# Reordering the pieces of a software-pipelined step on four engines, with the first attention and the last layer's end rebuilt

## The chip, the cores and the metric

The program runs on the 8 cores of one Trainium2 chip. Every core works alone on its own share of the tokens; nothing is exchanged between cores. The metric is the device time of one execution in microseconds, that of the slowest core.

## The reference, cut to what matters

The input is x of 4 sequences x 512 tokens x 128 features.

```python
x = layernorm(x + attn(x, Wq, Wk, Wv, Wo))   # 16 heads of 8, 4 key heads; each token sees its last 23
                                             # tokens and every 23rd token further back
y = x
for i in range(6):
    t = shift_tokens(y)                      # half of the features come from the token before
    q, k, v = split(t @ Wqkv[i], 3)          # 16 heads of 64
    q = rotary(l2norm(q) * q_scale[i]); k = rotary_inverse(l2norm(k) * k_scale[i])
    o = softmax(8 * q k^T, over the own window of 32 tokens and the one before) @ v
    y = o @ Wo[i] + y
    t = layernorm(shift_tokens(y)) * g[i] + b[i]
    a, gate = split(t @ W1[i] + b1[i], 2)
    y = (a * gelu(gate)) @ W2[i] + b2[i] + y
x = layernorm(x + y)
```

## The kernel before

Two cores share a sequence. A core holds 384 tokens, features on the 128 partitions, cut into 3 chunks of 128 tokens. Weights come from HBM layer by layer, one layer ahead, over the queue of SyncE (SP).

The first attention (`operands_a`, `scores_a`, `turn_a`, `mix_a`) goes over 12 blocks of 32 queries. Scores are made for two blocks at a time. VectorE takes the row maximum and subtracts it (`shift_a`), ScalarE takes the exponentials, four per block, each also summing its row (`exps_a`), TensorE transposes the four results through an identity (`turn_a`), ScalarE copies the transposed block to bf16 (`keep_turned`), VectorE makes the rounding remainder (`lower_turned`), and TensorE multiplies by the values two blocks later (`mix_a`). The layer norm behind it runs chunk by chunk between the blocks (`norm_a`).

The six layers are a loop of 72 units: unit n is one layer, one chunk and one quad of four heads, so a chunk is 4 units and a layer 12. All engines run the loop `for step in STEPS`, and each engine's own list in that loop fixes the order of the pieces. `unit(step, k, piece)` runs the piece for unit step + k. Unit n passes in order through

- `project(n, 1)` (keys) and `project(n, 0)` (queries) on TensorE, `squared` on ScalarE, `products` with the rotary tables on VectorE, `cross` (a transfer that swaps lanes, on SP), `add` on GpSimd;
- `lower_squares` on GpSimd, `sum_squares` on TensorE, `floor_squares` on VectorE, `log_norms` and `norms` on ScalarE, `lower_norms` on VectorE, `spread_norms` on TensorE, `normalise_keys` on VectorE;
- `scores` on TensorE, `find_peaks` and `shift` on VectorE, `exponents` on ScalarE, `invert_sums`, `divide`, `lower_probs` and `turn` on VectorE, `mix(n, 0)` and `mix(n, 1)` on TensorE, `keep_heads` on ScalarE;
- beside it `values` on TensorE, `copy_values` on ScalarE, `lower_values` on GpSimd.

Once per chunk comes the end of the layer: `chunk(step, since, piece)` runs the piece for chunk m at step 4(m+1) + since. These are `out_project` in four parts, `residual`, `ln_centre`, `ln_square`, `ln_var`, `ln_log`, `ln_rstd`, `ln_scale`, `ln_shift`; then the feed-forward part: `up(m, 1)`, a table load for Gelu, `gates`, a table load back, `up(m, 0)`, `hidden`, `down`, `next_x`; then `next_tokens` on ScalarE and GpSimd, which the next layer's `project` of that chunk waits for. "The FFN step" below is the step with `up` and `down` in it.

The pieces share PSUM banks, which gives waits besides those of the data: `mix(n, 0)` waits for `keep_heads(n - 1)`, `project` for the readers of the unit before, `sum_squares(n)` for `normalise_keys(n - 1)`, and `out_project(m, 0)` for `next_x(m - 1)`, since one bank (B_F) holds everything of a chunk's end. The line that makes the mix wait (in `mix`, half 0):

```python
pe.wait_ge(heads_kept, n)
```

`keep_clock` issues matmuls on zeros, whose results nobody reads: 20 at the start, one per block in four blocks of the first attention, four per step (`fill`) at the first and at the last steps of the loop.

## Time and profile before

| | |
|---|---|
| median of 2 runs | 492.26 us (489.15 to 495.37) |
| the profiled execution | 491.92 us |
| its span, first to last instruction of the slowest core (core 2) | 490.1 us |
| spans of the eight cores | 477.1 to 490.1 us |
| mean granted TensorE clock of the cores | 0.846 to 0.902 |
| busy in that span: TensorE, ScalarE, VectorE, GpSimd | 438.0, 368.4, 354.3, 268.1 us |

The profile is of one execution and of its slowest core. Times of instructions are microseconds from the span's start. A granted clock of 1.00 stands for 2.4 GHz and 0.50 for 1.2 GHz; an average over a stretch lies between (on this core 0.81 also occurs as a level of its own, early). The engine names are PE (TensorE), PEld (its weight loads), ACT (ScalarE), DVE (VectorE), POOL (GpSimd) and SP (SyncE, which issues the transfers). The main loop's first scores fall at 61 us and its last at 459 us.

### The profile page before, as it was taken

What the parts mean: (1) busy time and instruction counts of PE and PEld (TensorE: products, weight loads), DVE (VectorE), ACT (ScalarE), POOL (GpSimd) and SP (SyncE); (2) the same over time, 40 slices, a digit from 0 to 9 for tenths busy, and PEclk for the clock granted to TensorE, in tenths of its full rate; (3) what the DMA queues carried; (4) which work ended last, traced back from release to release, by engine and by line L of the source; (5) the groups of instructions that cost most, each with busy time, mean ns of one, the idle gap of its engine ahead of it and who ended that gap; (6) DMA issues with size and microseconds to landing.
All of it is one profiled execution on the core that took longest, in us unless ns stands there. A gap on an engine that the chain in (4) does not pass through costs nothing.

```text
span 490.1 us, 23089 instructions; the slowest of 8 cores (477.1 to 490.1 us)
## 1 busy us (share of the span) xinstructions
PE 438.0 (89%) x8782; PEld 341.5 (70%) x8782; DVE 354.3 (72%) x1136; ACT 368.4 (75%) x1466; POOL 268.1 (55%) x430
## 2 busy tenths in 40 slices
PE   9898898989899899888898989899988989898784
PEld 4566466768787787767686867777776767777663
DVE  3665477786888777788867688778889587788622
ACT  3567357585879877989969699778899588879834
POOL 1400377775567675577765566756778554656200
PEclk9655787776888859999979799698999599999977
DMA  7700133332333333333424333333334332221100
GB/s 161 232 2 1 44 120 101 109 108 88 122 112 100 110 92 118 125 101 105 135 90 125 102 110 104 115 89 123 123 111 122 97 106 94 78 68 65 49 1 17
DMA packets 36108, 47.46 MB, mean 97 GB/s; under 512 B 6688, under 2 KB 24992, under 8 KB 36000
## 3 DMA queue, kind: packets, MB, share of 16 engines
q1 hardware_dynamic: 36000, 45.98, 30.3%
q8 instruction: 72, 1.18, 1.1%
q14 instruction: 36, 0.29, 0.2%
HBM read 18.24 MB, written 0.20 MB: 38 GB/s over the span
## 4 chain that ended last, share of the span: by engine, by line
PE 57%; ACT 17%; issue 9%; DVE 7%; DMA 5%; POOL 2%; SPq 1%; DVEq 0%; ACTq 0%; POOLq 0%
PE PS L649 9%; PE PS L665 9%; PE PS L553 7%; ACT L889 7%; DMA crossed<-rsin 5%; PE PS L566 5%; PE PS L596 4%; PE PS L422 3%; ACT heads L861 3%; PE PS L696 3%; PE PS L581 2%; PE PS L619 2%; ACT gate L885 2%; POOL sq_lo L1172 2%; PE PS L464 2%
## 5 line engine op out<-in xcount | busy, mean ns | idle before, releaser
L1180 POOL TENSOR_TENSOR rsum<-rsum,crossed 128x256 f32<-128x256 f32 (+1 forms) x144 | 101.4, 704 | 111.9 <-DMA crossed<-rsin 111.9
L1172 POOL TENSOR_TENSOR sq_lo<-sq 128x256 bf16<-128x256 f32 (+1 forms) x144 | 85.8, 610 | 23.6 <-ACT sq L817 23.4
L842 ACT ACTIVATE pe<-sh,rn 128x64 f32<-128x64 f32 x288 | 96.6, 336 | 1.8
L817 ACT ACTIVATE sq<-PS 128x256 f32<-128x256 f32 (+1 forms) x144 | 52.8, 367 | 57.9 <-PE PS L553 57.0
L649 PE MATMUL PS<-pT,v_before 32*128 32x64 bf16 x1584 | 68.1, 196 | 15.5 <-ACT heads L861 15.5
L553 PE MATMUL PS<-xs,w_qkv 128*128 128x128 bf16 (+1 forms) x864 | 73.7, 228 | 0.6 <-DVE rsum L1034 0.4
L649 PEld LDWEIGHTS PS<-pT,v_before 32*128 32x128 bf16 x1584 | 45.9, 97 | 37.8 <-issue 26.8
L649 PE MATMUL PS<-pT,v_own 32*128 32x64 bf16 x1584 | 67.2, 195 | 0.0
L1034 DVE TENSOR_TENSOR rsin<-PS,rot 128x256 f32<-128x256 f32 (+1 forms) x144 | 55.0, 382 | 14.7 <-ACT sq L817 14.1
L553 PEld LDWEIGHTS PS<-xs,w_qkv 128*128 128x128 bf16 x864 | 57.7, 104 | 4.4 <-issue 2.0
L665 PE MATMUL PS<-heads,wo 128*128 128x128 f32 (+1 forms) x288 | 55.7, 324 | 4.8 <-ACT heads L861 4.5
L861 ACT ACTIVATE heads<-PS 64x64 f32<-64x64 f32 (+1 forms) x192 | 54.3, 307 | 7.3 <-PE PS L649 5.5
L1034 DVE TENSOR_TENSOR rsum<-PS,rot 128x256 f32<-128x256 f32 (+1 forms) x144 | 56.8, 394 | 0.2
L842 ACT ACTIVATION_READ_ACCUMULATOR pe<-sh,rn 128x1 f32 x288 | 53.7, 187 | 0.0
L665 PEld LDWEIGHTS PS<-heads,wo 128*128 128x128 f32 x288 | 44.6, 222 | 9.8 <-ACT heads L861 7.7
L649 PEld LDWEIGHTS PS<-pT,v_own 32*128 32x128 bf16 x1584 | 48.3, 97 | 0.0
L1165 POOL TENSOR_TENSOR w_qkv<-w_qkv 128x384 bf16<-128x384 f32 x48 | 39.6, 829 | 15.5 <-DMA w_qkv<-in_w_qkv 15.4
L889 ACT ACT_TABLE_LOAD x36 | 46.2, 1283 | 0.6
L1186 POOL TENSOR_TENSOR v_own<-v_own 128x256 bf16<-128x256 f32 x72 | 44.5, 618 | 1.2 <-ACT v_own L851 1.2
L566 PE MATMUL PS<-w_qkv,xs 128*128 128x256 bf16 x216 | 40.0, 297 | 5.1 <-issue 4.7
L1039 DVE TENSOR_SCALAR sumsq_sb<-PS 128x8 f32<-128x8 f32 x72 | 11.9, 166 | 44.4 <-PE PS L583 44.3
L1083 DVE TENSOR_TENSOR pn<-pn 128x256 bf16<-128x256 f32 x72 | 40.1, 557 | 1.9
(114 smaller groups left out, 960.4 us busy)
## 6 DMA issues: line engine op xcount, KB each, us to landing
crossed<-rsin SPq DMA_DIRECT2D x144, 128.0 KB, 2.1
w_qkv<-in_w_qkv SPq DMA_DIRECT2D x48, 192.0 KB, 3.2
v_before<-v_own SPq DMA_DIRECT2D x72, 96.0 KB, 2.1
w<-in_w SPq DMA_DIRECT2D x18, 192.0 KB, 3.1
wo<-in_wo SPq DMA_DIRECT2D x12, 256.0 KB, 3.1
v_before<-v_own SPq DMA_DIRECT2D x48, 32.0 KB, 1.9
rot<-in_rot SPq DMA_DIRECT2D x1, 768.0 KB, 6.7
wq_a_sb<-in_wq_a SPq DMA_DIRECT2D x1, 256.0 KB, 2.8
```

Of the source, the lines that this page charges most:

```text
L553: last = pe.matmul(PS[:, B_PROJ + c, j * P + u:(j + 1) * P], part(w_qkv[:, l % 2, 2 * qd + j, c * P:(c + 1) * P], a), part(xs[:, tokens(s) ...
L566: last = pe.matmul(PS[:, B_PROJ, 0:COLS], part(xs[:, tokens(s)], a), v_words[:, :, :, b], start=(i == 0), stop=(i == 2))
L649: last = pe.matmul(out[:, g, j, half], v[side][k, j * P:(j + 1) * P, a], p[k, j, side, b], start=(side == 0 and i == 0), stop=(side == 1 a ...
L665: last = pe.matmul(PS[:, B_F, columns(s, F_MIX)], wo[:, l % 2, hp, :], heads[:, hp, rest(s)], start=(hp == 0), stop=(hp == PAIRS - 1))
L817: act.activation(pairs_of(sq[:, n % R3, c, :])[:, :, u:], pairs_of(PS[:, B_PROJ + c, 0:COLS])[:, :, u:], ACT.Square).then_inc(squares[c], 1)
L842: last = act.activation(pe_[:, n % R3, cols], sh[:, n % R3, cols], ACT.Exp, scale=rn[:, n % R4, 2 * j + h:2 * j + h + 1], accum_out=total[ ...
L861: last = act.activation(dst, src, ACT.Copy)
L889: act.preload_act_table_set(name)
L1034: dve.tensor_tensor(pairs_of(out[:, n % R4, c, :])[:, :, u:], pairs_of(PS[:, B_PROJ + c, 0:COLS])[:, :, u:], table, ALU.mult).then_inc((co ...
L1172: pool.tensor_tensor(pairs_of(sq_lo[:, n % R3, c, :])[:, :, u:], pairs_of(words)[:, :, u:], pairs_of(part(words, HIGH))[:, :, u:], ALU.sub ...
L1180: pool.tensor_tensor(pairs_of(rsum[:, n % R4, c, :])[:, :, u:], pairs_of(rsum[:, n % R4, c, :])[:, :, u:], pairs_of(crossed[:, n % R4, c, ...
L1186: pool.tensor_tensor(part(words, LOW), words, part(words, HIGH), ALU.subtract).then_inc(v_parts, 1)
```

## The change

All lists of the main loop get a new order. Some pieces move to another step: `out_project` part 0 one step earlier, part 2 one step later, `gates` from the end of one step to the front of the next, `normalise_keys`, `add` and `squared(n, 0)` from the end of one step to the front of the next.

```diff
             for step in STEPS:                      # TensorE
-                norm_a(step + TICK_0)
                 unit(step, 2, project, 0)
-                chunk(step, 4, up, 1, f_xn, f_gates)
-                fill(step)
-                unit(step, -3, mix, 1)
-                chunk(step, 1, out_project, 0)
-                fill(step)
-                unit(step, 0, scores)
-                chunk(step, 2, out_project, 3)
-                fill(step)
-                unit(step, 1, spread_norms)
-                unit(step, 1, values)
-                chunk(step, 4, up, 0, f_gate, f_up)
-                chunk(step, 1, out_project, 1)
-                chunk(step, 2, ln_centre)
-                unit(step, -2, mix, 0)
-                unit(step, 2, sum_squares)
-                fill(step)
-                unit(step, 3, project, 1)
-                chunk(step, 2, ln_var)
-                chunk(step, 1, out_project, 2)
-                chunk(step, 4, down)
-                last_norm(step, QUADS + 1, z_centre)
+                unit(step, -3, mix, 1)
+                early_chunk(step, 4, up, 1, f_xn, f_gates)
+                unit(step, 0, scores)
+                fill(step)
+                chunk(step, 2, out_project, 2)
+                unit(step, 1, spread_norms)
+                norm_a(tick(step))
+                early_chunk(step, 4, up, 0, f_gate, f_up)
+                chunk(step, 2, out_project, 3)
+                fill(step)
+                first_last_norm(step, 0, z_centre)
+                first_last_norm(step, 1, z_variance)
+                unit(step, 3, project, 1)
+                chunk(step, 1, out_project, 1)
+                unit(step, 1, values)
+                chunk(step, 2, ln_centre)
+                fill(step)
+                unit(step, 2, sum_squares)
+                early_chunk(step, 4, down)
+                unit(step, -2, mix, 0)
+                chunk(step, 0, out_project, 0)
+                fill(step)
+                chunk(step, 2, ln_var)
+            up(LAST_FF - 1, 1, f_xn, f_gates)
+            up(LAST_FF, 1, f_xn, f_gates)
+            keep_clock(B_MIX, 2)
+            up(LAST_FF - 1, 0, f_gate, f_up)
+            up(LAST_FF, 0, f_gate, f_up)
+            down(LAST_FF - 1)
+            keep_clock(B_MIX, 1)
+            down(LAST_FF)
...
             for step in STEPS:                      # ScalarE, the new list
+                first_last_norm(step, 2, z_rstds)
+                unit(step, 2, squared, 0)
+                first_last_norm(step, 1, z_square)
+                early_chunk(step, 4, table, GELU)
+                early_chunk(step, 4, gates)
+                early_chunk(step, 4, table, LN_EXP)
                 chunk(step, 3, ln_rstd)
                 unit(step, -3, keep_heads, 0)
                 unit(step, -3, keep_heads, 1)
                 unit(step, -1, exponents)
+                unit(step, 1, copy_values)
+                unit(step, 3, squared, 1)
                 chunk(step, 2, ln_square)
+                norm_a(tick(step))
+                unit(step, 2, log_norms)
+                chunk(step, 4, next_tokens)
                 next_rotary(step, 4)
+                unit(step, 2, norms)
                 chunk(step, 2, ln_log)
...
             for step in STEPS:                      # VectorE, the new list
+                unit(step, 1, normalise_keys)
+                early_chunk(step, 4, hidden)
                 unit(step, 0, find_peaks)
+                unit(step, 0, shift)
                 unit(step, 2, floor_squares)
                 chunk(step, 3, ln_scale)
+                chunk(step, 3, ln_shift)
+                early_chunk(step, 4, next_x)
                 unit(step, -1, invert_sums)
+                norm_a(tick(step))
                 unit(step, -1, divide)
+                unit(step, 3, products, 1, 1)
                 unit(step, -1, lower_probs)
+                unit(step, 2, lower_norms)
+                unit(step, 3, products, 1, 0)
                 unit(step, 3, products, 0, 1)
...
                 unit(step, 3, products, 0, 0)
                 unit(step, -1, turn)
                 chunk(step, 1, residual)
...
             for step in STEPS:                      # GpSimd
-                first_norm(step + TICK_0, 6, lower_x)
-                unit(step, 2, add, 1)
-                unit(step, 3, lower_squares, 1)
-                chunk(step, 4, next_tokens)
-                unit(step, 3, lower_squares, 0)
-                unit(step, 2, add, 0)
-                next_weights(step, 1)
-                unit(step, 1, lower_values)
+                unit(step, 1, add, 1)
+                unit(step, 2, lower_squares, 0)
+                chunk(step, 3, z_add)
+                unit(step, 1, add, 0)
+                first_norm(tick(step), 6, lower_x)
+                next_weights(step, 1)
+                unit(step, 1, lower_values)
+                unit(step, 3, lower_squares, 1)
+                chunk(step, 4, next_tokens)
```

In the first attention the start issues 10 zero matmuls in place of 20 (`START_FILL`), and every `turn_a` one of its own (`TURN_FILL`, 12 in all, in place of the four). The transfers of its weights go out from ScalarE's queue, each with its own semaphore, so `queries_a` waits for x and Wq alone. The first scores wait for the first half of the keys alone, and the second half and the values are made behind them. `scores_a` writes its four masks first and then goes over the four head groups twice. `exps_a` is one exponential for two blocks, without row sums: the values get a column of ones, so `mix_a` makes the sums. `keep_turned` copies in f32, and the remainder (`lower_turned`) is made by GpSimd in two blocks of three and by VectorE in the third.

```diff
             def exps_a(j):
+                act.wait_ge(a_shifted, j + 1)
+                act.activation(sha[:, j % 2, :, :], sha[:, j % 2, :, :], ACT.Exp, scale=SCALE_A).then_inc(a_exp, 1)
...
             def turn_a(w):
+                keep_clock(A_T + w % 2, TURN_FILL)
+                pe.wait_ge(a_exp, w // 2 + 1)
...
                 for g in range(KV_A):
-                    rows = slice(g * COPIES_A * HD_A, (g + 1) * COPIES_A * HD_A)
                     pe.matmul(PS[:, A_S + g, 0:2 * KEYS_A], ident_b[:, :], mask_a[:, 2 * j:2 * j + 2, :],
                               start=True, stop=False, skip_group_check=True)
-                    for i in range(2):
+                for i in range(2):
+                    for g in range(KV_A):
+                        rows = slice(g * COPIES_A * HD_A, (g + 1) * COPIES_A * HD_A)
...
+        def splitter(w):
+
+            return 0 if w % 3 == 2 else 1
```

At the end the last chunk (`LAST_FF`, m = 17) gets a PSUM bank and buffers of its own, so it waits no longer for the chunk before (m = 16). The feed-forward parts of these two chunks leave the loop and run side by side behind it, between one pair of table loads in place of two. The sum for the final layer norm is made early by GpSimd (`z_add`), and the first chunk's final norm runs inside the loop (`first_last_norm`).

```diff
+        def f_bank(m):
+
+            return B_F if m < LAST_FF else B_PROJ + 1
...
+            table(LAST_FF, GELU)
+            gates(LAST_FF - 1)
+            gates(LAST_FF)
+            table(LAST_FF, LN_EXP)
```

## Rows read from the trace of the kernel before

**Rows 1.** Cores: span and mean granted TensorE clock

```profile
core 2: 490.1 us, clock 0.846
...
core 5: 477.1 us, clock 0.902
```

**Rows 2.** Windows of four units each: length, busy (instructions) by engine, clock, DMA

```profile
265.83:290.07 24.24, 21.86 (x449) 17.70 (x448) 18.00 (x60) 18.43 (x73) 13.97 (x24) 0.86 0.33 104
...
336.89:357.29 20.40, 19.79 (x449) 16.23 (x449) 17.30 (x61) 17.83 (x73) 13.43 (x22) 0.98 0.37 118
...
sum 353.30, PE 321.20 PEld 262.17 DVE 277.34 ACT 290.61 POOL 222.94; mean PE 20.07 PEld 16.39 DVE 17.33 ACT 18.16 POOL 13.93
```

**Rows 3.** Waits, 63 to 450 us: us in total, times, longest

```profile
ACT sq L817 <- PE PS L553: 50.6, 75, 2.1
DVE sumsq_sb L1039 <- PE PS L583: 43.2, 58, 1.7
...
PE PS L649 <- ACT heads L861: 14.4, 13, 1.3
...
PE PS L581 <- POOL sq_lo L1172: 5.7, 6, 1.5
...
PE PS L665 <- ACT heads L861: 3.7, 15, 0.3
```

**Rows 4.** Timeline of one FFN step: start, us, engine, line [idle before]

```profile
218.28 1.28 ACT L889 ACT_TABLE_LOAD   x1
...
218.76 0.26 PE L649 MATMUL PS<-pT,v_before 32*128 32x64 bf16 x6
...
219.22 0.29 PE L612 MATMUL PS<-mask_sb,ident_b_sb 128*128 128x128 bf16 x2
...
219.57 0.88 ACT L885 ACTIVATE gate<-PS,vec 128x128 f32<-128x128 f32 x3
...
222.68 0.25 PE L649 MATMUL PS<-pT,v_before 32*128 32x64 bf16 x3 [0.87 <-ACT heads L861]
```

**Rows 5.** Timeline of TensorE from the start to the second scores

```profile
1.19 7.18 PE L422 MATMUL PS<-filler 128*128 128x512 bf16 x20 [1.19 <-DVE filler L937]
...
8.21 2.74 PE L431 MATMUL PS<-x_in,wq_a_sb 128*128 128x384 f32 x8
...
12.32 2.04 PE L437 MATMUL PS<-wv_a_sb,xe 128*76 128x32 f32 x24
...
17.43 0.31 PE L450 MATMUL PS<-mask_a_sb,ident_b_sb 128*128 128x152 bf16 x1 [1.71 <-DVE sha L974]
...
17.90 0.31 PE L450 MATMUL PS<-mask_a_sb,ident_b_sb 128*128 128x152 bf16 x1
```

**Rows 6.** Timeline of TensorE in the first attention, one block

```profile
28.13 1.07 PE L464 MATMUL PS<-ident_sb,pa 128*76 128x128 f32 x4
...
29.36 0.59 PE L422 MATMUL PS<-filler 128*128 128x512 bf16 x1
...
29.74 1.06 PE L464 MATMUL PS<-ident_sb,pa 128*76 128x128 f32 x4
```

**Rows 7.** Groups by line, whole span: count, busy us, mean ns, idle before

```profile
L1165 POOL TENSOR_TENSOR w_qkv<-w_qkv 128x384 bf16<-128x384 f32 x48 | 39.6, 829 | 15.5 <-DMA w_qkv<-in_w_qkv 15.4
...
L759 ACT ACTIVATE pa<-sha 128x76 f32<-128x76 f32 x48 | 12.0, 252 | 2.9 <-DVE sha L974 2.8
```

**Rows 8.** Timeline of TensorE ahead of the main loop's first projection

```profile
48.35 1.91 PE L422 MATMUL PS<-filler 128*128 128x512 bf16 x4
```

**Rows 9.** Windows in the first attention: length, busy by engine, clock

```profile
26.00:28.00 2.00, 2.00 (x13) 0.79 (x11) 0.69 (x1) 1.52 (x10) 0.00 (x0) 0.50 0.01 4
```

**Rows 10.** Timeline from the last scores to the end

```profile
459.84 0.42 DVE L1062 TENSOR_REDUCE peak<-PS 128x4 f32<-128x256 f32 x1
...
461.52 1.28 ACT L889 ACT_TABLE_LOAD   x1
...
476.89 0.31 ACT L878 ACTIVATE f_rs<-f_lnv 128x128 f32<-128x128 f32 x1
...
487.85 0.29 DVE L1131 TENSOR_TENSOR z_out<-PS,lnt_a 128x128 f32<-128x128 f32 x1 [0.30 <-ACT lnt_a L910]
```

More of the change, by code:

```diff
@@ L1120, in next_x @@
                 dve.wait_ge(f_down, m + 1)
[L1121 to L1127 removed]
+                if l == DEPTH - 1:
+                    dve.wait_ge(z_base, s + 1)
```

321 lines of the change are left out of this document (178 added, 143 removed).

## The prediction, made before the result was known

> **What bounds the kernel now.** I read the cores first, then the windows of the main loop, then the waits, then single stretches of the timeline. The cores differ by 13 us although they do the same work, and the one with the lower granted clock is the longer [rows 1]; so TensorE's speed is part of the time. In the windows the reader is to compare busy time with length: from unit 8 to unit 71, 63 units took 353.30 us [rows 2], 22.4 for a chunk of four. Per chunk TensorE was busy 321.20/15.75 = 20.4 us, ScalarE 18.5, VectorE 17.6, GpSimd 14.2. No engine fills the 22.4. The two windows shown are the shortest and the longest of whole chunks: 20.40 at a clock of 0.98, 24.24 at 0.86, with ScalarE's work the same within 0.6 us. So the loop is three nearly balanced engines that hold each other up in turn.
>
> The waits say where [rows 3]. ScalarE waits for projections (50.6 us) and VectorE for the sums of squares (43.2 us), both from TensorE; TensorE itself waits for ScalarE's copies of the heads (14.4 + 3.7 us) and for GpSimd's part of the squares (5.7 us). The timeline of an FFN step shows how these belong together [rows 4]: ScalarE loads a table, makes the gates, loads the other table, and only then copies the heads; TensorE stands 0.87 us before a mix that needs the copy, with `sum_squares`, `project(., 1)` and `down` queued behind it. Afterwards ScalarE waits in turn for that projection. TensorE is the bound in ordinary steps, ScalarE in FFN steps, and the time is nearer to the sum of the two than to the larger.
>
> **The main loop.** In the new list the mix stands last but for one piece, behind `project(., 1)`, `values`, `sum_squares` and `down`; the largest wait of that kind, 1.3 us, is shorter than these pieces. `lower_squares` for a unit no longer stands behind an `add` that waits for the lane transfer, so the 5.7 us go too. That removes 14.4 + 3.7 + 5.7 = 23.8 us in a stretch of 387/22.4 = 17.3 chunks, 1.4 per chunk. Late next is `spread_norms` of the step behind: it needs `norms`, which ScalarE reaches only after its whole list. From the end of the gates ScalarE needs a load of 1.28 us and an ordinary step, (18.5 - 2 x 1.28 - 0.88)/4 = 3.8, together 5.0 us; TensorE comes there after about a step of its own, 20.4/4 = 5.1. It is nearly a tie, so the wait that returns is anything from 0 to 1.4 per chunk; I take 0.6. Net 0.8 x 17.3 = 14 us.
>
> Bounds: if every chunk became like the shortest, (22.4 - 20.40) x 17.3 = 35 us less; if every chunk became like the longest, 1.84 x 17.3 = 32 us more. Further moves I cost at nothing. `out_project(m, 0)` now stands at the end of the FFN step and waits for `next_x` of the chunk before; behind it stands the next step's projection. The cover is the mix ahead of it; without it the piece itself shows, about as long as another VectorE piece of 128 columns, 0.29 us [rows 10], 5 us in all, inside the bound. `hidden` ahead of `find_peaks` makes VectorE wait for `up(m, 0)` with the scores' shift behind it; the exponentials that need the shift come a step later. `copy_values` on ScalarE holds GpSimd's `lower_values`, and behind that SP's next pair of value transfers; these are needed two steps later. The lane transfer keeps its place, a step and a bit ahead of the `add` that reads it.
>
> **Start and first attention.** Twenty zero matmuls run from 1.19 us for 7.18 us, and the queries begin at 8.21 [rows 5]. Ten end 3.6 us earlier. The values (2.04 us) no longer stand ahead of the first scores, but still ahead of the second, at 17.43 us before. The gain there is at most 3.6 + 2.0, and about 0.9 if the queries (2.74 us) take twice as long for lack of warm-up; I take 2.5, nearer to the lower end, because VectorE's and ScalarE's preparation also has to fit in.
>
> From there the blocks are bound by TensorE at a granted clock of 0.50, the 1.2 GHz level: it is busy all 2.00 us of a window in which ScalarE is busy 1.52 and VectorE 0.69 [rows 9]. So what ScalarE saves (four exponentials of 252 ns per block turn into half of one long one [rows 7]) is off the path, and so is the remainder moved to GpSimd: 829 ns for 384 columns [rows 7] make some 1.1 us for 512, eight times, with eight weight splits of 829 ns between, 15.5 of about 30 us. If that cover is gone, a mix waits behind two weight splits, 1.7 us in every third block, at most 6.6 us. On TensorE a score block takes 4 x 0.47 us [rows 5]. Its columns alone are 8 x 152 at 1.2 GHz, 1.0 us; between 1.0 and 1.9 I take 1.3, by the nearest row: 24 matmuls of 32 rows, their row groups alternating as in the new order, went by in 0.46 us (from 218.76 to 219.22) [rows 4]. Five blocks give 3.0 us. The Trainium skill (TensorEngine Tiling (Array Packing), Key Properties) says that a change of tiling mode drains the engine, while tiles of one mode run in parallel; the new order changes mode twice in place of eight times, which by that rule would put the block near its lower end, 1.5 us more over five blocks. No row here shows a drain by itself.
>
> Against it stand eight more zero matmuls, 0.38 us each from 29.36 to 29.74 [rows 6]: 3.0 us, which just eats the gain as long as the clock stays at 0.50. Two zero matmuls fewer stand ahead of the first projection, 1.91/4 x 2 = 1.0 us [rows 8]. If the denser work brings the 2.4 GHz level, the 31 us from 17.43 to 48.35 shrink by up to 10 before VectorE's part holds them; if not, by nothing. I take 1.5, since the clock sits at the lower level in the window shown although it has zero matmuls on either side. Together 2.5 + 3.0 - 3.0 + 1.0 + 1.5 = 5 us, bounds -3 (GpSimd late) to +13.
>
> **The end.** From the last `find_peaks` at 459.84 to `f_rs` of the last chunk at 476.89 + 0.31 pass 17.4 us [rows 10]. In there lies the whole FFN part of chunk 16, from the table load at 461.52; in the new order it comes later, beside that of chunk 17. Its loads and gates alone are 2 x 1.28 + 0.88 = 3.4 us, the lower bound of the gain; the upper is 17.4 less two ordinary steps at the pace of the shortest chunk (2 x 5.1), 7.2, since the last unit still has two steps and its copy of heads ahead of it. I take 6, nearer to the upper: in the old order nearly all of the FFN part's matmuls stand between the mixes too. From there to the last z_out at 488.14 pass 10.9 us; side by side, the second part adds its gates (0.88) and the final norm has one chunk less, so I count 0.5 less. Together 6.5 us, bounds 3 to 8.
>
> One pair of table loads goes, 2 x 1.28 = 2.6 us by the rows, and the next instruction starts 0.01 us behind the load (219.56 to 219.57 [rows 4]). The Trainium skill (ScalarE: Activation LUTs, What ACT_TABLE_LOAD costs) states about 2.66 us for a switch, the load and a drain behind it; by the page the pair would be 5.3 and the sum 2.7 us lower, 463. The trace shows no such drain, so the row decides.
>
> **Sum.** Against the profiled execution's 491.92 us (span 490.1 and 1.8 around it, 0.3 below the median of 492.26): 491.9 - 14 - 5 - 6.5 = 466 us.
>
> **Rivals.** *Only the ends gain.* ScalarE is the bound over a whole FFN step, and the wait taken from the mix comes back in full at `spread_norms`: 491.9 - 11.5 = 480 us. For it speaks the near tie above; against it, that ordinary steps could use the slack. *Everything goes together.* Each chunk comes to the 20.40 of the best, and the first attention gets the higher clock: 491.9 - 35 - 10 - 8 = 439. The rows have such chunks, but with a clock near 1. *Slower, by the clock.* TensorE's idle time, now scattered, gathers in one wait behind each FFN step, the granted clock falls there, and chunks come to the longest one's 24.24 us: 491.9 + 32 - 11.5 = 512. It makes the kernel slower once a chunk is longer than 22.4 + 11.5/17.3 = 23.1 us. For it speaks that the long window has the lower clock; against it, that TensorE's work per chunk stays and its waits go down.
>
> **How the numbers follow.** Forecast 0.50, with a range of its own from 456 to 476; only the ends 0.22; everything together 0.13; slower 0.07; the rest, 0.08, is a partly late transfer or GpSimd, between 480 and 490. A measurement of this kernel can tell some 2%, 10 us, from no change. Below 482: the forecast, everything together, three quarters of the ends' case and little else, 0.80; within 2%, 0.13; slower, 0.07. The range 450 to 485 leaves out most of the case of 439 and the case of 512.
>
> **What would show it.** TensorE's waits for the copies of the heads near 2 us in place of 18, and for the squares near none; a new wait of `spread_norms` for `lower_norms` under 1 us per chunk; a mean chunk of 21.6 us. The second scores of the first attention near 15 us, the first projection near 45. From the last `find_peaks` to the end 24 us in place of 30. The forecast is wrong if ScalarE's idle time per chunk does not fall below 3.5 us, if the granted clock of the main loop falls, or if GpSimd's remainders hold up `mix_a`.

## The result, and the profile after

The changed kernel takes 446.13 us (median of 11 runs, 442.99 to 449.21), the kernel before 493.85 (10 runs, 489.15 to 501.63); the ratio, from the executions that no lower-clocked die lengthened, is 0.9075, 95% interval 0.9031 to 0.912. It is faster, by more than forecast: 446 lies below the range that began at 450, between the forecast of 466 and the rival "everything together" of 439, and nearer to the rival. The profiled execution of before took 491.92 us and that of after 451.36. The stretches below, medians of the eight cores of these two, add up to 41.3 us where the medians of the runs differ by 47.7; single rows of after are read from core 6.

Cores, as in [rows 1]:

```profile
core 3: 449.6 us, clock 0.846
core 4: 437.6 us, clock 0.918
...
core 6: 444.2 us, clock 0.906
```

To see where the time went I cut each profiled run at three marks: the first projection of the main loop, the first and the last `find_peaks`. Medians of the eight cores, in us; the idle time of TensorE is the length of the loop less its busy time there.

| stretch | before | after | change | forecast |
|---|---|---|---|---|
| start to first projection | 49.75 | 37.65 | -12.1 | -5 |
| projection to first `find_peaks` | 12.45 | 11.85 | -0.6 | |
| loop, first to last `find_peaks` | 390.85 | 367.40 | -23.5 | -14 |
| last `find_peaks` to the end | 30.55 | 25.50 | -5.1 | -6.5 |
| TensorE busy in the loop | 355.0 | 347.5 | -7.5 | |
| TensorE idle in the loop | 35.8 | 19.1 | -16.7 | -14 |

The whole loop as one window of core 6 of after: length, busy time (instructions) of TensorE, weight load, VectorE, ScalarE and GpSimd, clock, DMA share, GB/s. It stands for [rows 2]: 20.7 us for four of the 71 units, where [rows 2] had 22.4.

```profile
50.90:418.70 367.80, 346.96 (x8097) 283.32 (x8103) 335.37 (x1024) 325.08 (x1281) 270.66 (x408) 0.93 0.37 114
```

Its waits from 52 to 416 us answer to [rows 3]. TensorE's waits for the heads and for `sq_lo` are gone. ScalarE's wait for the projections shrank from 50.6 us to 2.6 and VectorE's for the sums of squares from 43.2 to 2.9, though ScalarE now waits 22.1 us for `values` (L611), where it waited 8.7 (core 2 of before, 63 to 450 us). The wait that the prediction expected back is the second line, `spread_norms` for `lower_norms`: 4.8 us, 0.28 per chunk where it counted 0.6. The fullest engines are now TensorE, busy 346.96 of 367.80 us (94%), and VectorE, 335.37 (91%).

```profile
ACT v_own L915 <- PE PS L611: 22.1, 33, 1.8
...
PE PS L641 <- DVE rn_lo L1127: 4.8, 13, 0.7
...
DVE sumsq_sb L1121 <- PE PS L628: 2.9, 6, 0.8
PE PS L737 <- ACT gate L949: 2.8, 8, 0.5
...
ACT sq L881 <- PE PS L598: 2.6, 6, 1.0
```

TensorE from the start to the second scores, timeline of core 6, answers to [rows 5]: the queries begin at 5.66 in place of 8.21, the second scores at 14.23 in place of 17.43, and a score block takes 0.67 us (14.23 to 14.64 + 0.26) in place of 4 x 0.47.

```profile
1.19 4.14 PE L454 MATMUL PS<-filler 128*128 128x512 bf16 x10 [1.19 <-DVE filler L1007]
5.66 2.82 PE L463 MATMUL PS<-x_in,wq_a_sb 128*128 128x384 f32 x8 [0.33 <-DMA wq_a_sb<-in_wq_a]
...
14.23 0.48 PE L485 MATMUL PS<-mask_a_sb,ident_b_sb 128*128 128x152 bf16 x4
14.64 0.26 PE L490 MATMUL PS<-ka,qa 32*128 32x76 bf16 x8
```

Two windows of the first attention in the same columns as above, beside [rows 9]: the granted clock (third from the right) is 0.81 and 0.60 on core 6, where it was 0.50 on core 2 of before. On the other seven cores of after it is 0.81 in both windows.

```profile
14.00:18.00 4.00, 3.67 (x43) 2.77 (x44) 2.62 (x4) 2.28 (x4) 1.17 (x2) 0.81 0.95 271
...
26.00:30.00 4.00, 3.87 (x48) 3.06 (x48) 2.40 (x4) 2.29 (x4) 2.08 (x3) 0.60 0.02 6
```

The end, beside [rows 10]: from the last `find_peaks` to `f_rs` 14.7 us (17.4 before), from there to the last z_out 8.8 (10.9 before). The last chunk's `f_rs` now lies in a buffer that the trace names w_qkv.

```profile
418.72 0.42 DVE L1144 TENSOR_REDUCE peak<-PS 128x4 f32<-128x256 f32 x1
...
433.06 0.31 ACT L942 ACTIVATE w_qkv<-w_qkv 128x128 f32<-128x128 f32 x1
...
441.90 0.29 DVE L1211 TENSOR_TENSOR z_out<-PS,lnt_a 128x128 f32<-128x128 f32 x1 [0.34 <-ACT lnt_a L974]
```

### The profile page after: what moved, and what is told of

It reads as the page before. It is cut to its first block, busy times and chain, and to the rows that moved or that the text cites. A ratio compares the mean times of both kernels' runs of the same rounds, so it can differ in the third digit from the quotient of the medians.

```text
span 449.6 us, 22990 instructions; the slowest of 8 cores (437.6 to 449.6 us)
## 1 busy us (share of the span) xinstructions
PE 423.0 (94%) x8785; PEld 339.8 (76%) x8785; DVE 375.2 (83%) x1127; ACT 361.9 (80%) x1374; POOL 295.6 (66%) x441
## 4 chain that ended last, share of the span: by engine, by line
PE 62%; DVE 13%; ACT 12%; issue 9%; DMA 2%; SPq 1%; DVEq 0%; POOL 0%; ACTq 0%
PE PS L713 10%; PE PS L694 10%; PE PS L598 9%; PE PS L611 4%; PE PS L641 4%; PE PS L664 4%; PE PS L454 3%; ACT L953 3%; PE PS L745 3%; PE PS L737 3%; ACT pe L906 2%; PE PS L657 2%; DVE rn_lo L1127 2%; DVE rsin L1116 2%; ACT gate L949 1%
## 5 line engine op out<-in xcount | busy, mean ns | idle before, releaser
L1263 POOL TENSOR_TENSOR rsum<-rsum,crossed 128x256 f32<-128x256 f32 (+1 forms) x144 | 104.9, 729 | 6.4 <-DMA crossed<-rsin 6.4
L1269 POOL TENSOR_TENSOR v_own<-v_own 128x256 bf16<-128x256 f32 x72 | 49.3, 685 | 85.0 <-ACT v_own L915 84.6
L1255 POOL TENSOR_TENSOR sq_lo<-sq 128x256 bf16<-128x256 f32 (+1 forms) x144 | 96.9, 673 | 5.6 <-ACT sq L881 5.6
L598 PE MATMUL PS<-xs,w_qkv 128*128 128x128 bf16 (+1 forms) x864 | 77.4, 230 | 2.4 <-ACT v_own L915 1.1
L598 PEld LDWEIGHTS PS<-xs,w_qkv 128*128 128x128 bf16 x864 | 59.6, 104 | 12.2 <-issue 6.8
L1116 DVE TENSOR_TENSOR rsin<-PS,rot 128x256 f32<-128x256 f32 (+1 forms) x144 | 56.7, 394 | 4.5 <-ACT sq L881 4.0
L915 ACT ACTIVATE v_own<-PS 128x256 f32<-128x256 f32 x72 | 27.7, 384 | 32.2 <-PE PS L611 31.2
L1248 POOL TENSOR_TENSOR w_qkv<-w_qkv 128x384 bf16<-128x384 f32 x48 | 41.0, 858 | 11.0 <-DMA w_qkv<-in_w_qkv 11.0
L713 PEld LDWEIGHTS PS<-heads,wo 128*128 128x128 f32 x288 | 43.6, 218 | 5.8 <-issue 0.5
L611 PE MATMUL PS<-w_qkv,xs 128*128 128x256 bf16 x216 | 39.5, 296 | 2.3 <-issue 1.8
L1159 DVE TENSOR_TENSOR pn<-pe,rtotal 128x256 f32<-128x256 f32 x72 | 38.6, 537 | 2.4
```

Of the source, the lines that this page charges most:

```text
L598: last = pe.matmul(PS[:, B_PROJ + c, j * P + u:(j + 1) * P], part(w_qkv[:, l % 2, 2 * qd + j, c * P:(c + 1) * P], a), part(xs[:, tokens(s) ...
L611: last = pe.matmul(PS[:, B_PROJ, 0:COLS], part(xs[:, tokens(s)], a), v_words[:, :, :, b], start=(i == 0), stop=(i == 2))
L713: last = pe.matmul(PS[:, f_bank(m), columns(s, F_MIX)], wo[:, l % 2, hp, :], heads[:, hp, rest(s)], start=(hp == 0), stop=(hp == PAIRS - 1))
L1116: dve.tensor_tensor(pairs_of(out[:, n % R4, c, :])[:, :, u:], pairs_of(PS[:, B_PROJ + c, 0:COLS])[:, :, u:], table, ALU.mult).then_inc((co ...
L1255: pool.tensor_tensor(pairs_of(sq_lo[:, n % R3, c, :])[:, :, u:], pairs_of(words)[:, :, u:], pairs_of(part(words, HIGH))[:, :, u:], ALU.sub ...
L1263: pool.tensor_tensor(pairs_of(rsum[:, n % R4, c, :])[:, :, u:], pairs_of(rsum[:, n % R4, c, :])[:, :, u:], pairs_of(crossed[:, n % R4, c, ...
```

## The experiments

Names beginning with a, c or d are edits of the changed kernel, with b of the kernel before. All of them, in the order of the text; the stretches are medians of eight cores of one profiled run, and a ratio is left out where too few executions bear one.

| kernel | time, us | ratio to before (95%) | first projection | loop | end | TensorE idle / busy in loop | clock in loop |
|---|---|---|---|---|---|---|---|
| before | 493.9 | 1 | 49.8 | 390.9 | 30.6 | 35.8 / 355.0 | 0.91 |
| after | 446.1 | 0.908 (0.903 to 0.912) | 37.7 | 367.4 | 25.5 | 19.1 / 347.5 | 0.93 |
| a_pe | 533.5 | 1.089 (1.083 to 1.094) | 38.2 | 445.9 | 27.4 | 58.3 / 388.1 | 0.84 |
| a_dve | 618.8 | not given | 37.4 | 534.7 | 25.4 | 76.3 / 457.8 | 0.67 |
| a_act | 450.7 | not given | 37.3 | 366.7 | 25.2 | 31.1 / 335.3 | 1.00 |
| a_pool | 441.4 | 0.896 (0.891 to 0.902) | 36.9 | 363.8 | 25.2 | 19.6 / 345.1 | 0.94 |
| a_actpool | 451.6 | 0.907 (0.897 to 0.918) | 37.4 | 368.4 | 25.3 | 30.8 / 337.4 | 0.99 |
| a_mix | 490.1 | 0.978 (0.953 to 1.004) | 37.3 | 402.4 | 25.1 | 41.1 / 360.7 | 0.91 |
| b_mix | 500.4 | 1.016 (1.009 to 1.022) | 49.2 | 390.7 | 32.6 | 41.3 / 349.3 | 0.95 |
| b_keys | 509.5 | 1.021 (1.005 to 1.038) | 49.2 | 407.5 | 31.0 | 39.7 / 367.7 | 0.89 |
| b_both | 487.1 | 0.998 (0.989 to 1.007) | 49.9 | 386.7 | 32.6 | 36.8 / 349.9 | 0.95 |
| b_shift | 484.0 | 0.979 (0.969 to 0.990) | 48.5 | 381.0 | 32.2 | 38.5 / 342.6 | 0.98 |
| b_pe | 519.1 | 1.053 (1.045 to 1.062) | 48.9 | 410.6 | 32.8 | 46.0 / 365.4 | 0.89 |
| c_order | 454.9 | 0.939 (0.919 to 0.959) | 44.3 | 361.8 | 25.4 | 24.0 / 338.0 | 0.99 |
| b_order | 488.8 | not given (before there 491.0) | 45.1 | 388.0 | 30.3 | 36.0 / 353.6 | 0.92 |
| b_fill | 490.3 | 0.994 (0.981 to 1.008) | 48.3 | 389.7 | 30.4 | 36.2 / 354.0 | 0.92 |
| c_turn0 | 444.9 | 0.912 (0.899 to 0.924) | 37.5 | 363.3 | 25.3 | 22.1 / 341.8 | 0.96 |
| c_start20 | 451.4 | 0.917 (0.908 to 0.926) | 39.8 | 367.8 | 25.3 | 24.0 / 344.0 | 0.95 |
| d_ffn | 450.4 | 0.918 (0.910 to 0.925) | 37.1 | 362.6 | 30.2 | 24.5 / 337.4 | 0.99 |
| a_best | 443.0 | 0.903 (0.898 to 0.908) | 37.5 | 361.6 | 25.6 | 22.9 / 338.5 | 0.98 |

**Whose list is it?** One engine's list of the main loop put back whole. My theory was TensorE's, by the late mix; the rivals were GpSimd's (squares no longer behind an `add`) and ScalarE's (gates at the start of a step). The full lists are those of the diff ahead of the prediction; of each, the lines that matter below. a_pe:

```diff
 unit(step, 1, spread_norms)
+unit(step, 1, values)
...
-unit(step, 3, project, 1)
-unit(step, 1, values)
 chunk(step, 2, ln_centre)
+unit(step, -2, mix, 0)
 unit(step, 2, sum_squares)
+unit(step, 3, project, 1)
...
-unit(step, -2, mix, 0)
```

a_dve:

```diff
-unit(step, 3, products, 1, 1)
 unit(step, -1, lower_probs)
+unit(step, 3, products, 0, 1)
 unit(step, 2, lower_norms)
...
 unit(step, -1, turn)
+unit(step, 3, products, 1, 1)
 chunk(step, 1, residual)
+unit(step, 2, normalise_keys)
+unit(step, 3, products, 1, 0)
```

a_act:

```diff
-unit(step, 2, squared, 0)
-early_chunk(step, 4, gates)
 unit(step, -3, keep_heads, 0)
...
+unit(step, 3, squared, 0)
 unit(step, 2, norms)
+early_chunk(step, 3, gates)
```

a_pool:

```diff
-unit(step, 1, add, 1)
-unit(step, 2, lower_squares, 0)
-unit(step, 1, add, 0)
+unit(step, 2, add, 1)
+unit(step, 3, lower_squares, 1)
+chunk(step, 4, next_tokens)
+unit(step, 3, lower_squares, 0)
+unit(step, 2, add, 0)
 next_weights(step, 1)
```

> The changed kernel with TensorE's main-loop list alone put back to the old order (mix of the even windows ahead of the sums of squares and of the key projection, score rotation as before); lists of ScalarE, VectorE and GpSimd, first attention and end stay new. If the loop's gain comes from TensorE's order, above all the late mix (the prediction's reason), the loop from the first to the last find_peaks goes back from 366 to 385-391 us and the kernel to 465-472. If it comes from GpSimd's list (squares no longer behind the add) or from ScalarE's, TensorE's own order is worth 5 us at most: loop 366-372, kernel 446-452.

> The changed kernel with VectorE's list alone put back (keys normalised at the end of the step, products of the queries ahead of those of the keys). VectorE is busy over 90 per cent of the new loop. If its order only follows from the others', it costs 0-8 us: loop 366-375. If the early products (so the lane transfer and GpSimd's add) are what the loop waited for, the loop goes back to 380-391 and the kernel to 460-472.

> The changed kernel with ScalarE's list alone put back (gates at the end of the step ahead of the copies of the heads, exponentials ahead of both squarings, squares of the queries behind those of the keys). If TensorE's order does it, the late mix covers the late copies and this costs 5 us at most: loop 366-372, kernel 446-452. If ScalarE's order does it, the loop goes back to 380-391 and the kernel to 460-472.

> The changed kernel with GpSimd's list alone put back (add of the keys of the next but one unit first, lower_squares of the keys behind it, queries' squares third). If the rival is right that GpSimd's list made the loop (a square's remainder no longer behind an add that waits for the lane transfer), the loop goes back to 380-391 and the kernel to 460-472. If TensorE's order does it, 0-6 us: loop 366-372, kernel 446-452.

ScalarE's and GpSimd's lists carry nothing that can be told: the loops are 366.7 and 363.8. That rules out both rivals, and a step of the prediction with them: the wait for `sq_lo` does not return with GpSimd's old list (1.3 us on core 4). What takes it away is the order of keys and queries: with GpSimd's old list throughout, it is 6.4 us before, 4.0 in b_mix and 1.2 in b_keys (core 4, 63 to 400 us; the b kernels are described below). TensorE's and VectorE's old lists cost far more than any theory said, 78 and 167 us in the loop. They don't undo the change; each no longer fits the other list. In a_pe `values` stands again behind `spread_norms`, while VectorE reads that bank with the products of the queries, which are now last (waits, core 6):

```profile
PE PS L611 <- DVE rsum L1116: 21.3, 31, 1.0
```

In a_dve it is the other way round: `project(., 1)` is early, and VectorE reads its bank last (core 6):

```profile
ACT v_own L915 <- PE PS L611: 99.3, 42, 4.1
...
PE PS L598 <- DVE rsum L1116: 53.6, 44, 1.5
```

**Both unneeded lists back at once**, to see whether each covered for the other, and **the late mix alone**, taken out of the new order and put into the old. The edit

```diff
 chunk(step, 2, ln_centre)
+unit(step, -2, mix, 0)
 fill(step)
 unit(step, 2, sum_squares)
 early_chunk(step, 4, down)
-unit(step, -2, mix, 0)
```

is a_mix, and b_mix is

```diff
 chunk(step, 2, ln_centre)
-unit(step, -2, mix, 0)
 unit(step, 2, sum_squares)
...
 chunk(step, 4, down)
+unit(step, -2, mix, 0)
```

> The changed kernel with the lists of both ScalarE and GpSimd put back, those of TensorE and VectorE new. One at a time neither cost anything that can be told (450.7 and 441.4 us beside 446.1). If the loop's gain lies wholly in TensorE's and VectorE's lists, 440-452 us, loop 362-370. If the two new lists cover for each other (each enough to bring the squares in time), the squares' and heads' waits come back: loop 378-390, kernel 458-470.

> The changed kernel with one line moved back on TensorE: mix of the even windows stands again ahead of the sums of squares (behind project of the keys, values and ln_centre) in place of behind them and down; all else stays new. If the late mix is the loop's gain, as the prediction has it, TensorE's wait for the copies of the heads comes back with 12-18 us, the loop goes from 366 to 380-388 and the kernel to 460-467. If ScalarE's new list, which makes the gates at the start of the step, or the key projection and values ahead of the mix are cover enough, the wait stays under 4 us and the kernel within 446-450.

> The kernel before with one line moved on TensorE: mix of the even windows behind down, at the end of the step; nothing else. By the prediction's reason the waits for the heads (18 us) go and something like half comes back at spread_norms: loop 391 to 377-382, kernel 478-484. If the order of keys and queries on TensorE and VectorE is the gain and the late mix is only cover, 0-5 us, kernel 487-494; slower if the mix delays the copies of the heads and so the next chunk.

a_actpool keeps the whole gain, so the two lists don't cover for each other. In a_mix one line costs 35 us of loop, 22 of TensorE's idle time and 13 of its busy time, but not by the wait that I had named. Its waits (TensorE, core 4, 64 to 410 us): the heads bring 5.3 us, `spread_norms` 15.4, and `out_project(m, 0)` behind `next_x` 5.8.

```profile
PE PS L641 <- DVE rn_lo L1127: 15.4, 26, 1.1
PE PS L713 <- DVE x L1206: 5.8, 11, 0.5
PE PS L694 <- ACT heads L925: 5.3, 10, 0.6
```

So the mix behind `sum_squares` is first of all work that lies over the chain `sum_squares`, floor, Ln, Exp, `lower_norms`, `spread_norms`: ahead of it, it makes that chain start later. The prediction had this chain as the place where the wait taken from the mix would come back; the late mix relieves it. In the old order the same line gains nothing: the loop stays at 390.7 and the kernel is 1.6% slower. In b_mix the wait for the heads at the mix is gone, as forecast, but others took its place (TensorE, core 4): the next projection waits for `copy_values`, `down` for `hidden`.

```profile
PE PS L553 <- ACT v_own L851: 11.0, 14, 0.9
PE PS L696 <- DVE hid L1113: 5.7, 14, 0.5
PE PS L581 <- POOL sq_lo L1172: 4.0, 4, 1.4
```

**Building the two lists up in the kernel before.** b_keys puts keys first on TensorE and VectorE, b_both adds the late mix to it, b_shift and b_pe each add one of the two lists' remaining moves. b_keys on TensorE, then on VectorE:

```diff
 unit(step, 1, spread_norms)
-unit(step, 1, values)
 chunk(step, 4, up, 0, f_gate, f_up)
+unit(step, 3, project, 1)
+unit(step, 1, values)
...
 unit(step, -2, mix, 0)
 unit(step, 2, sum_squares)
-unit(step, 3, project, 1)
```

```diff
+unit(step, 1, normalise_keys)
 unit(step, 0, find_peaks)
...
 unit(step, -1, lower_probs)
+unit(step, 3, products, 1, 1)
 unit(step, 2, lower_norms)
+unit(step, 3, products, 1, 0)
 unit(step, 3, products, 0, 1)
 unit(step, 3, products, 0, 0)
 unit(step, -1, turn)
-unit(step, 3, products, 1, 1)
 chunk(step, 1, residual)
-unit(step, 2, normalise_keys)
-unit(step, 3, products, 1, 0)
```

b_shift on VectorE, beside b_both:

```diff
+chunk(step, 4, hidden)
 unit(step, 0, find_peaks)
-chunk(step, 4, hidden)
+unit(step, 0, shift)
 unit(step, 2, floor_squares)
 chunk(step, 3, ln_scale)
-unit(step, -1, invert_sums)
 chunk(step, 3, ln_shift)
-unit(step, 0, shift)
-unit(step, -1, divide)
 chunk(step, 4, next_x)
+unit(step, -1, invert_sums)
+unit(step, -1, divide)
```

b_pe on TensorE, beside b_both (of its pieces, those that changed step or place most):

```diff
 unit(step, 2, project, 0)
-chunk(step, 4, up, 1, f_xn, f_gates)
 unit(step, -3, mix, 1)
-chunk(step, 1, out_project, 0)
+chunk(step, 4, up, 1, f_xn, f_gates)
...
+chunk(step, 2, out_project, 2)
 unit(step, 1, spread_norms)
...
-chunk(step, 2, ln_var)
-chunk(step, 1, out_project, 2)
...
 unit(step, -2, mix, 0)
+chunk(step, 0, out_project, 0)
+chunk(step, 2, ln_var)
```

> The kernel before with keys first on TensorE and VectorE alone: project of the keys and then values stand ahead of the mix and the sums of squares, the products of the keys ahead of those of the queries, the keys' normalising at the start of the next step; the mix stays ahead of the sums of squares, and ScalarE, GpSimd, first attention and end stay as before. If this order is the loop's gain, the loop goes from 391 to 366-375 and the kernel to 468-478. If the late mix is needed for it, the waits for the heads stay at 12-18 us, loop 383-391, kernel 485-494.

> The kernel before with both edits whose single runs were slower (1.016 and 1.021): the mix of the even windows behind down and keys first on TensorE and VectorE. If each is worth its own and they add, TensorE's idle time in the loop stays at 40 us or more, the loop at 391-410 and the kernel at 495-515. If each one uncovers a wait that the other covers (late mix: the projection waits for copy_values; keys first: spread_norms waits for lower_norms because the mix stands ahead of the sums of squares), the loop comes to 365-375, TensorE's idle time to 20-30 and the kernel to 466-476.

> The kernel before with the late mix and keys first (loop 387 us) and, besides, the rest of VectorE's new list: shift right behind find_peaks, hidden ahead of find_peaks, invert_sums behind the FFN pieces. With keys first and the late mix alone, VectorE waited 24 us at invert_sums for ScalarE's exponentials, 1.6 us in every FFN step. If that wait is what is left of the loop's gain, it falls under 8 us, the loop comes to 367-375 and the kernel to 467-476. If the FFN pieces of TensorE's list are what is left, the loop stays at 383-389.

> The kernel before with the late mix and keys first and, besides, the rest of TensorE's new list: the pieces of the output projection and of the FFN where the changed kernel has them; VectorE's list keeps its old shift and invert_sums. If the FFN pieces' places are what is left of the loop's gain, the loop comes from 387 to 367-375 and the kernel to 467-476. If VectorE's wait for the exponentials is, it stays at 20 us or more and the loop at 383-389.

Keys first alone made the loop 17 us longer: 4 us of it are idle time of TensorE, 13 its busy time at a clock of 0.89. With the mix ahead of `sum_squares`, `spread_norms` waits (TensorE, core 4; 3.7 us before).

```profile
PE PS L596 <- DVE rn_lo L1045: 11.3, 16, 1.0
PE PS L689 <- DVE f_n L1107: 6.0, 14, 0.6
```

With both, that wait is gone and the loop comes to 386.7, where I expected 365 to 375. Left are (waits, core 4, 61 to 445 us) VectorE's wait at `invert_sums` for ScalarE's exponentials, 1.5 us in every FFN step, and the projection's for `copy_values`.

```profile
DVE rtotal L1073 <- ACT pe L842: 24.0, 16, 1.6
...
PE PS L553 <- ACT v_own L851: 11.5, 17, 0.9
```

b_shift removes the first (5.2 us left) but gains only 6 us of loop: an expectation that missed. TensorE's idle time stays at 38.5; the second wait is still there.

```profile
PE PS L553 <- ACT v_own L851: 11.7, 16, 0.9
...
DVE rtotal L1073 <- ACT pe L842: 5.2, 14, 0.5
```

b_pe is slower than before by 5%: `out_project(m, 0)` at the end of the FFN step waits for `next_x`, which VectorE's old order makes late (core 4).

```profile
DVE rtotal L1073 <- ACT pe L842: 23.4, 16, 1.6
...
PE PS L665 <- DVE x L1121: 20.6, 14, 1.7
```

Loops in this order: before 390.9, late mix 390.7, keys first 407.5, both 386.7, both with VectorE's rest 381.0, both with TensorE's rest 410.6, all of it (a_actpool, which has the new attention and end besides) 368.4. From 386.7, VectorE's rest is worth 5.7 less and TensorE's 23.9 more, together 18.3 less. The gain is in none of the parts; it is in their fit.

**First attention.** c_order and b_order exchange the order of the score matmuls alone, c_turn0 and b_fill the zero matmuls ahead of the transposes, c_start20 the number at the start.

b_order, of which c_order is the reverse:

```diff
 for g in range(KV_A):
-    rows = slice(g * COPIES_A * HD_A, (g + 1) * COPIES_A * HD_A)
     pe.matmul(PS[:, A_S + g, 0:2 * KEYS_A], ident_b[:, :], mask_a[:, 2 * j:2 * j + 2, :],
...
-    for i in range(2):
+for i in range(2):
+    for g in range(KV_A):
+        rows = slice(g * COPIES_A * HD_A, (g + 1) * COPIES_A * HD_A)
```

b_fill, then c_turn0 and c_start20:

```diff
+keep_clock(A_T + w % 2, 1)
 pe.wait_ge(a_exp, w + 1)
...
 mix_a(w - LAG_A)
-if w < BLOCKS_CHUNK + LAG_A:
-    keep_clock(A_END, 1)
```

```diff
-START_FILL, TURN_FILL = 10, 1
+START_FILL, TURN_FILL = 10, 0
```

```diff
-START_FILL, TURN_FILL = 10, 1
+START_FILL, TURN_FILL = 20, 1
```

> The changed kernel without the zero matmul ahead of every block's transposes in the first attention (ten at the start and the others stay). If these twelve hold the granted clock up (0.76 in place of 0.51 over the attention), the clock there falls to 0.5-0.6 and the first projection comes at 41-47 us in place of 37.7. If the regrouped scores are the gain and the zero matmuls only cost (about 0.5 us each), the clock stays and the projection comes at 32-37.

> The changed kernel with the score matmuls of the first attention in the old order: mask and both blocks of one head group after another, in place of four masks and then blocks whose row groups alternate. If the order is the gain, a score block takes 1.5-2.4 us again in place of 0.8, and the first projection comes at 41-47 us in place of 37.7. If the clock is the gain and comes from the zero matmuls, the block takes 1.0-1.2 and the projection comes at 38-40.

> The kernel before with a zero matmul ahead of the transposes of all twelve blocks of the first attention, where the changed kernel has it, in place of the four behind a mix; nothing else. If the zero matmuls lift the granted clock, it goes from 0.51 to 0.7 or more and the first projection from 49.8 to 40-46 us. If the clock comes from something else in the rebuilt attention, it stays near 0.5 and eight more zero matmuls put the projection at 50-54.

> The kernel before with the score matmuls of the first attention in the new order alone (four masks, then blocks whose row groups alternate). The prediction put the new order at 0.6 us a block, 3 us over five; the changed kernel with the old order had its first projection 6.7 us later, a block 2.2 us long in place of 0.8. If TensorE alone is the bound in the old attention, the first projection comes 6-8 us earlier, 42-44 in place of 49.8, and the kernel at 484-488. If ScalarE's exponentials per head group hold the blocks as soon as TensorE is quicker, as with the zero matmuls (48.3), it comes at 46-49.

> The changed kernel with twenty zero matmuls at the start in place of ten. By the prediction's term the shorter start is worth 2.5 us: queries at 8.2 in place of 6.0 us, first projection at 39.5-41 in place of 37.7. If ten are too few and the queries pay in clock, or if the keys' and masks' preparation is what the first scores wait for, it stays at 37-38.5 or comes earlier.

The order of the scores is worth 6.7 us in the new attention (44.3 against 37.65) and 4.7 in the old. Groups of c_order, then of after (TensorE, core 6, 0 to 52 us: count, busy us, mean ns, idle before). Masks and blocks overlap in time, so the two busy times of a list are not to be added.

```profile
L486 PE MATMUL PS<-mask_a_sb,ident_b_sb 128*128 128x152 bf16 x24 | 6.5, 272 | 1.2 <-DVE ka L1032 1.0
L489 PE MATMUL PS<-ka,qa 32*128 32x76 bf16 x48 | 6.5, 225 | 0.0
```

```profile
L485 PE MATMUL PS<-mask_a_sb,ident_b_sb 128*128 128x152 bf16 x24 | 3.0, 261 | 1.2 <-DVE ka L1033 1.0
...
L490 PE MATMUL PS<-ka,qa 32*128 32x76 bf16 x48 | 1.6, 215 | 0.0
```

One matmul is as long as before (215 to 225 ns); the new order lets them run beside each other, and the 48 blocks take 1.6 us in place of 6.5. In the timeline, from the first mask to the end of the last block, a score block lasts 1.97 us at a granted clock of 0.50, 1.51 at 0.81 and 1.43 at 1.00 in the old order (c_order, cores 6, 1 and 5). In the new order it lasts 0.93, 0.66 and 0.61 (b_order on core 6, after on core 4, d_ffn on core 5). That at 0.50, from b_order:

```profile
17.30 0.69 PE L449 MATMUL PS<-mask_a_sb,ident_b_sb 128*128 128x152 bf16 x4 [1.72 <-DVE sha L975]
17.92 0.31 PE L454 MATMUL PS<-ka,qa 32*128 32x76 bf16 x8
```

The Trainium skill says (TensorEngine Tiling (Array Packing), Key Properties) that a change of tiling mode drains the engine and that different tiles run in parallel; these rows agree with it. How much each of the two brings they do not separate.

What the order brings depends on the clock, and 6.7 us is a middle value. In c_order the clock from 14 us to the first projection differed between the cores: at 0.96 and 0.99 (cores 3 and 5) the projection came at 39.9 and 38.9 us, at 0.63 to 0.72 (cores 0, 1, 6 and 7) at 45.4 to 46.7. The new order feels it less: 35.8 and 35.6 us at 0.99 and 1.00 (d_ffn, which has the attention of after, cores 3 and 5), 37.5 to 38.1 at 0.65 to 0.70 (c_turn0, which lacks the twelve zero matmuls, cores 0, 1, 4 and 5). So the order is worth 3 to 4 us at the high clock and some 8 at the low one.

Without the twelve zero matmuls the projection comes at 37.5 as well, so they neither gain nor cost; the clock from 14 to 36 us then lies between 0.66 and 0.92 by core, with them between 0.76 and 0.81. Put into the kernel before they go with a higher clock, 0.81 in the windows of core 6 below in place of the 0.50 of [rows 9], and bring 1.5 us, their own time included. TensorE is still busy all of the first window; in the second ScalarE is the full one, busy 3.97 of 4.00 us with its exponentials per head group.

```profile
34.00:38.00 4.00, 4.00 (x50) 2.99 (x48) 3.11 (x6) 3.70 (x21) 0.00 (x0) 0.81 0.02 6
38.00:42.00 4.00, 2.17 (x33) 1.70 (x33) 2.58 (x8) 3.97 (x22) 0.00 (x0) 0.81 0.00 0
```

In b_order, too, ScalarE has no idle time left in the window below, and the new order gains 2 us less than in the new attention. That the one is the reason for the other is argued, not shown.

```profile
34.00:38.00 4.00, 3.87 (x38) 3.05 (x36) 2.77 (x4) 4.00 (x22) 0.00 (x0) 0.50 0.01 2
```

Ten zero matmuls more at the start cost 2.15 us.

**The end, and a better version.**

d_ffn (and the calls of `LAST_FF - 1` behind the loop go):

```diff
-if (step - since) // QUADS - 1 < LAST_FF - 1:
+if (step - since) // QUADS - 1 < LAST_FF:
```

a_best is a_pool and c_turn0 in one.

> The changed kernel with the FFN of chunk 16 back in the loop, four steps behind its mixes like every other chunk's; the last one stays behind the loop. By the prediction's sum, taking it out of the loop is 6 of the end's gain: the end from the last find_peaks goes from 25.4 to 30-32 us and the kernel to 450-453. If the end's gain comes from the first chunk's final norm inside the loop and from the last steps' order, 25-28 us and 445-449.

> The changed kernel with two parts taken back that runs showed to bring nothing: GpSimd's list as before the change, and no zero matmuls ahead of the transposes of the first attention. If GpSimd's new list costs 1 per cent (VectorE's busy time in the loop 325 in place of 334 us), 437-443 us and a ratio of 0.887-0.90; if the 441 us of its own run was chance, 443-448 us and a ratio of 0.90-0.912.

With the FFN of chunk 16 back in the loop the end is 30.2 us again, 4.7 more: nearly the whole of the end's gain is that edit. By medians of the cores it takes 5.1 us ahead of `f_rs` and adds 0.4 behind it; the rest of the change costs 1.8 ahead and gains 2.2 behind. a_best cannot be told from the changed kernel (0.903 and 0.908, their intervals overlap), though a_pool's interval lies just below; whether GpSimd's new list costs 1% stays open.

## Why the prediction missed

*What bounds the kernel.* The reading fits what came: three nearly balanced engines, waits that follow from each other, a best chunk of 20.40 that shows what a fitting order would give. The loop after runs at 20.7 a chunk (367.4/17.75). What bounds it now stays open: it is as long with VectorE busy 325.6 us (a_pool, 363.8) as with 335.9 (c_turn0, 363.3).

*Main loop, 14 forecast, 23.5 measured.* The waits that were to go (18.1 for the heads, 5.7 for the squares) went. Two steps failed. The first is the wait that returns at `spread_norms`: 0.6 per chunk assumed, 0.28 measured, since the late mix is cover for that chain (15.4 us with the mix ahead of it in a_mix, 3.4 in after, both on core 4 from 64 to 410 us). With 0.28 the sum would have been 1.4 - 0.28 = 1.1 per chunk, 19 us; 16.7 show as idle time, as smaller waits came in, 2.8 us for the gates among them. The second is that "TensorE's work per chunk stays": its busy time fell by 7.5 us, at a clock of 0.93 in place of 0.91, and is not in the sum at all. The 7.5 can't be added as a gain of their own, for with ScalarE's old list TensorE is busy 335 us at 1.00 and idle 31, and the loop is the same 366.7. Adding up one engine's waits came near TensorE's idle time (14 and 16.7) by luck, for the wrong cause: no part of the two lists brings it alone (b_mix, b_keys, b_both), and GpSimd's list, to which the prediction gave the 5.7, isn't needed for it (a_pool).

Of the moves costed at nothing one was tested, and it had the cover that was named: without the mix ahead of it, `out_project(m, 0)` shows with 5.8 us (a_mix; 5 estimated), and with VectorE's old order with 20.6 (b_pe).

*Start and first attention, 5 forecast, 12.1 measured.* The start was right: 2.5 against 2.15 (c_start20). The term that failed is the score blocks: 1.3 us each forecast, 0.67 measured, 3.0 against 6.7 us in sum. Part of that is size: at the 0.50 that the term assumed a block takes 0.93 (b_order). That is under the lower bound of 1.0, columns at 1.2 GHz one after the other, since blocks of different row groups run at the same time: the eight take 0.31 us, where their 608 columns in a row are 0.51 by the same count. The other part, from 0.93 to 0.67, is the clock, which the sum kept apart. It did rise, and the 1.5 taken for it is what the zero matmuls brought in the old attention (b_fill); between the cores of c_order it is worth some 7 us, so order and clock can't be priced one by one. The zero matmuls' 3.0 us did not show (0.2 in c_turn0). The rest, 12.1 - 2.15 - 6.7 = 3.3 us, no run separates; the exponentials are a likely part, since ScalarE is full in places where the old ones meet the quicker TensorE, and that is argued only.

*The end, 6.5 forecast, 5.1 measured.* Taking out the FFN of chunk 16 was put at 6 and measured 4.7 (d_ffn). The split was off: ahead of `f_rs` 2.7 us went, behind it 2.1 in place of 0.5 (core 6 against core 2; medians of the cores 3.3 and 1.8). The price of the pair of table loads no run here shows by itself.

*Rivals.* "Only the ends" is out: the loop fell. "Everything together" had the loop too short by 11.5 us, the forecast too long by 9.5; the truth lies between the two. "Slower, by the clock" did not happen, but a_dve shows that lists that do not fit cost clock as well: in its profiled execution (627 us) the loop is 144 us longer than before, of which 40 are idle time and 103 are TensorE's own work at a clock of 0.67.

*What would show it.* Met: head and square waits, under 1 us per chunk at `spread_norms`, second scores at 14.2, ScalarE's idle time ((367.4 - 325.1)/17.75 = 2.4 a chunk), the end at 25.5. The clock of the loop did not fall, and TensorE does not wait for GpSimd's remainders in `mix_a` (core 6, 5 to 38 us). Missed: the first projection, 37.7 in place of 45, and the mean chunk, 20.7 in place of 21.6.

## What to carry to other kernels

In a hand-written order for several engines, cost a moved piece by what starts earlier behind it, not only by the wait in front of it: the mix's worth lay in the chain of `sum_squares`. Test such an order whole; moves that are slower without their counterparts (1.016, 1.021, 1.053) can be parts of a gain of 9%, and putting back one list of a matched pair measures the mismatch, not the list's share. Where matmuls of few rows stand in a row, order them so that neighbours use different row groups, and take their serial time for no bound.

## What the runs showed of the hardware

A VectorE subtraction of four elements per partition, `lower_norms`, is as long as 0.5 us on average. Groups on core 4, 64 to 400 us, of before and of after:

```profile
L1045 DVE TENSOR_TENSOR rn_lo<-rn 128x4 bf16<-128x4 f32 x61 | 15.6, 255 | 0.0
```

```profile
L1127 DVE TENSOR_TENSOR rn_lo<-rn 128x4 bf16<-128x4 f32 x65 | 33.2, 510 | 2.6 <-ACT rn L894 2.2
```

Its shortest is 145 ns in both kernels, and what lengthens it is a GpSimd instruction that is running. In these windows the subtraction takes 145 to 154 ns wherever no GpSimd instruction runs beside it, 21 times of 61 before and 3 of 65 after. In all the other 62 cases of after, and in 35 of the other 40 of before, it ends 13 to 24 ns behind the end of a GpSimd instruction; the 5 left over take 152 to 155 ns. One case, GpSimd and then VectorE (after, core 4):

```profile
203.08 0.79 POOL L1255 TENSOR_TENSOR sq_lo<-sq 128x256 bf16<-128x256 f32 x1
203.32 0.57 DVE L1127 TENSOR_TENSOR rn_lo<-rn 128x4 bf16<-128x4 f32 x1
```

The Trainium skill (SBUF — State Buffer, Who interferes with whom) says that a VectorE instruction with two SBUF inputs contends with a GpSimd instruction that reads SBUF; the rows agree, since this one has both inputs there. The products, with one input in PSUM, stay at 0.39 us.

VectorE's busy time in the loop rose from 308 to 334 us with the same 1024 or 1025 instructions, while GpSimd's went from 254 to 270. By an estimate from the rows, 255 ns more in each of 71 units, some 18 of the 26 us are this subtraction. It is not GpSimd's list alone: with GpSimd's old list the two engines are busy 326 and 261 us (a_pool), and 334 and 259 in b_shift, where only TensorE's and VectorE's lists changed.
